# A gated recurrence in paired fp16 products: high and low state side by side in one 128-column matmul

## The diff under test

In the reset, update and candidate products the passes "high weight by high state" and "high weight by low state" become one: each high weight block is loaded once, and its matmul reads the high and the low state as 128 columns and writes two halves of a PSUM bank. The pass of the low weights comes first, and all 16 paired matmuls come behind the wait for the low part. VectorE reads the two halves in two operations, the second of which waits for the first. The attention product keeps its three passes.

```diff
-        ps_r, ps_z, ps_c = (psum("ps_" + n, [P, 2, KT, B])[:, 0] for n in "rzc")
+        pair_r, pair_z, pair_c = (psum("ps_" + n, [P, 2, KT, B]) for n in "rzc")
+        ps_r, ps_z, ps_c = pair_r[:, 0], pair_z[:, 0], pair_c[:, 0]
...
+            def paired_product(ps_pair, w, data, lo_ready, n, done):
+
+                def weight(wp, k, m):
+                    return wt[w][:, wp, k, m * P:(m + 1) * P]
+
+                for m in range(KT):
+                    for k in range(KT):
+                        pe.matmul(ps_pair[:, 0, m], weight(1, k, m), data[:, 0, k], start=m == 0 and k == 0, stop=False,
+                                  skip_group_check=True)
+                pe.wait_ge(lo_ready, n)
+                for m in range(KT):
+                    for k in range(KT):
+                        mm = pe.matmul(ps_pair[:, :, m], weight(0, k, m), data[:, :, k], start=False, stop=k == KT - 1,
+                                       skip_group_check=True)
+                mm.then_inc(done, 1)
...
-                step_product(ps_r, "u_r", last_state(g, s), h_ready, products(g, s), r_acc)
+                paired_product(pair_r, "u_r", last_state(g, s), h_ready, products(g, s), r_acc)
...
-                step_product(ps_z, "u_z", last_state(g, s), h_ready, products(g, s), z_acc)
+                paired_product(pair_z, "u_z", last_state(g, s), h_ready, products(g, s), z_acc)
...
-                step_product(ps_c, "u_h", rh_parts, rh_ready, products(g, s), c_acc)
+                paired_product(pair_c, "u_h", rh_parts, rh_ready, products(g, s), c_acc)
...
-            def add_projection(dst, ps_step, w, proj, g, s, acc_sem, done):
-
-                dve.wait_ge(acc_sem, products(g, s))
+            def add_projection(dst, ps_pair, w, proj, g, s, acc_sem, first_done, done):
+
+                n = products(g, s)
+                dve.wait_ge(acc_sem, n)
                 i = W16.index(w)
-                dve.scalar_tensor_tensor(dst, ps_step, unscale[:, i:i + 1], at_step(proj, s), ALU.mult, ALU.add)\
+                dve.scalar_tensor_tensor(dst, ps_pair[:, 0], unscale[:, i:i + 1], at_step(proj, s), ALU.mult, ALU.add)\
+                    .then_inc(first_done, 1)
+                dve.wait_ge(first_done, n)
+                dve.scalar_tensor_tensor(dst, ps_pair[:, 1], unscale[:, i:i + 1], dst, ALU.mult, ALU.add)\
                     .then_inc(done, 1)
```

More of the change, by code:

```diff
@@ L133, in gru_ffn_kernel @@
         taken = {n: sem(n + "_taken") for n in PRODUCTS}
+        r_half, z_half, c_half = sem("r_half"), sem("z_half"), sem("c_half")
         r_pre, z_pre, c_pre = sem("r_pre"), sem("z_pre"), sem("c_pre")
@@ L1214, in _ @@
         def _(dve):
-            def add_projection(dst, ps_step, w, proj, g, s, acc_sem, done):
-                dve.wait_ge(acc_sem, products(g, s))
+            def add_projection(dst, ps_pair, w, proj, g, s, acc_sem, first_done, done):
+                n = products(g, s)
+                dve.wait_ge(acc_sem, n)
                 i = W16.index(w)
-                dve.scalar_tensor_tensor(dst, ps_step, unscale[:, i:i + 1], at_step(proj, s), ALU.mult, ALU.add)\
+                dve.scalar_tensor_tensor(dst, ps_pair[:, 0], unscale[:, i:i + 1], at_step(proj, s), ALU.mult, ALU.add)\
+                    .then_inc(first_done, 1)
+                dve.wait_ge(first_done, n)
+                dve.scalar_tensor_tensor(dst, ps_pair[:, 1], unscale[:, i:i + 1], dst, ALU.mult, ALU.add)\
                     .then_inc(done, 1)
             def reset_pre(g, s):
-                add_projection(rg, ps_r, "u_r", rproj, g, s, r_acc, r_pre)
+                add_projection(rg, pair_r, "u_r", rproj, g, s, r_acc, r_half, r_pre)
             def reset_state(g, s):
@@ L1238, in update @@
             def update(g, s):
-                add_projection(zg, ps_z, "u_z", zproj, g, s, z_acc, z_pre)
+                add_projection(zg, pair_z, "u_z", zproj, g, s, z_acc, z_half, z_pre)
             def candidate_pre(g, s):
-                add_projection(hc, ps_c, "u_h", hproj, g, s, c_acc, c_pre)
+                add_projection(hc, pair_c, "u_h", hproj, g, s, c_acc, c_half, c_pre)
             def blend(g, s):
```

## The program it belongs to

```python
def step(h, xs):                      # 128 steps, h is (64, 512)
    xzt, xrt, xht = xs                # x @ W_z, x @ W_r, x @ W
    z = sigmoid(xzt + h @ U_z + vz)
    r = sigmoid(xrt + h @ U_r + vr)
    hh = tanh(xht + r * h @ U + vh)   # (r * h) @ U
    return (1.0 - z) * h + z * hh
x = x + cumsum(states @ attn_W.T + bias)          # over the 512 features
y = modulated(x)                                  # (x * ys) @ cond_weight * d
x = x + sigmoid(mix_r(y) @ W_r.T) * (relu(mix_k(y) @ W_k.T) ** 2 @ W_v.T)
```

## The kernel as it stood

| | before |
|---|---|
| time, median of 3 runs | 2020.42 us |
| profiled execution, its own time | 2020.19 us |
| span of that execution in the profile | 2018.2 us |
| PE busy | 1986.7 us (98%) |
| PE weight loads (PEld) busy | 1748.7 us (87%) |
| VectorE (DVE) busy | 1278.5 us (63%) |
| ScalarE (ACT) busy | 567.9 us (28%) |
| GpSimd (POOL) busy | 476.6 us (24%) |
| granted TensorE clock | 0.998 |

### Profiler output for the unedited kernel

How to read it: one execution, slowest core, us unless ns; L and a number is a source line. 1 busy time by engine, 2 the same in 40 slices (tenths; PEclk the granted TensorE clock), 3 DMA queues, 4 the chain that set the end, 5 groups by cost and what they waited for, 6 DMA issues and landing times.

```text
span 2018.2 us, 67589 instructions
## 1 busy us (share of the span) xinstructions
PE 1986.7 (98%) x29952; PEld 1748.7 (87%) x29952; DVE 1278.5 (63%) x2285; ACT 567.9 (28%) x1120; POOL 476.6 (24%) x454
## 2 busy tenths in 40 slices
PE   8999999999999999999999999999999999999999
PEld 8878888888888888888888888888888888888888
DVE  5777666565665757656666566656656566575765
ACT  3234133131321313223132231313313132131324
POOL 0112313122140321403214032231312214032142
PEclk9999999999999999999999999999999999999999
DMA  7222634435344352443434444253443534435332
GB/s 295 106 106 75 227 110 127 147 108 164 99 137 137 111 163 93 141 135 126 139 106 140 132 128 140 94 165 109 127 147 100 167 110 136 140 107 166 129 108 83
DMA packets 82763, 266.30 MB, mean 132 GB/s; under 512 B 9297, under 2 KB 10449, under 8 KB 80082
## 3 DMA queue, kind: packets, MB, share of 16 engines
q1 hardware_dynamic: 82514, 262.32, 40.3%
HBM read 232.93 MB, written 29.36 MB: 130 GB/s over the span
## 4 chain that ended last, share of the span: by engine, by line
PE 89%; DVE 7%; issue 2%; ACT 1%; DMA 0%; DVEq 0%; SPq 0%; ACTq 0%
PE ps L426 20%; PE ps L428 19%; PE ps L427 19%; PE ps_c L433 8%; PE ps_r L433 8%; PE ps_z L433 7%; PE ps_last L433 7%; DVE x_parts L1307 1%; DVE work L1219 1%; DVE yy L1357 0%; DVE rh_parts L1228 0%; DVE work L1247 0%; ACT work L812 0%; PE ps_z L717 0%; ACT work L822 0%
## 5 line engine op out<-in xcount | busy, mean ns | idle before, releaser
L426 PE MATMUL ps<-x_parts,home 128*128 128x512 f32 (+1 forms) x1088 | 418.8, 385 | 3.0 <-issue 2.9
L428 PE MATMUL ps<-x_parts,home 128*128 128x512 f32 (+1 forms) x1088 | 411.6, 378 | 0.0
L427 PE MATMUL ps<-x_parts,home 128*128 128x512 f32 (+1 forms) x1088 | 410.9, 378 | 0.0
L1161 POOL TENSOR_TENSOR work<-work 128x256 f32<-128x256 f32 x127 | 105.3, 829 | 1255.5 <-ACT work L812 1255.5
L812 ACT ACTIVATE work<-work 128x256 f32<-128x256 f32 x254 | 105.8, 417 | 867.8 <-DVE work L1219 867.8
L426 PEld LDWEIGHTS ps<-x_parts,home 128*128 128x128 f32 x1088 | 206.0, 189 | 38.9 <-issue 3.8
L428 PEld LDWEIGHTS ps<-x_parts,home 128*128 128x128 f32 x1088 | 205.7, 189 | 38.8
L427 PEld LDWEIGHTS ps<-x_parts,home 128*128 128x128 f32 x1088 | 206.2, 189 | 35.9
L433 PE MATMUL ps_c<-rh_parts,w_u_h 128*128 128x64 f16 x6096 | 202.5, 193 | 11.2 <-issue 10.1
L433 PEld LDWEIGHTS ps_c<-rh_parts,w_u_h 128*128 128x128 f16 x6096 | 187.7, 98 | 15.5 <-issue 12.1
L433 PEld LDWEIGHTS ps_r<-now_parts,w_u_r 128*128 128x128 f16 x5712 | 173.2, 98 | 31.1 <-issue 31.1
(11 more groups left out here) (150 smaller groups left out, 2903.0 us busy)
## 6 DMA issues: line engine op xcount, KB each, us to landing
home<-kept_cond SPq DMA_DIRECT2D x60, 512.0 KB, 4.7
home<-kept_key SPq DMA_DIRECT2D x60, 512.0 KB, 4.7
home<-kept_gate SPq DMA_DIRECT2D x60, 512.0 KB, 3.9
home<-kept_value SPq DMA_DIRECT2D x60, 512.0 KB, 3.8
home<-kept_w_r SPq DMA_DIRECT2D x56, 512.0 KB, 4.3
home<-kept_w_z SPq DMA_DIRECT2D x56, 512.0 KB, 4.7
raw<-x SPq DMA_DIRECT2D x64, 256.0 KB, 4.0
att<-x SPq DMA_DIRECT2D x60, 256.0 KB, 3.4
```

What stands on the lines that cost most here:

```text
L426: pe.matmul(ps_tile, w(0, k, m), data[:, 0, k], start=first, stop=False, **group)
L427: pe.matmul(ps_tile, w(0, k, m), data[:, 1, k], start=False, stop=False, **group)
L428: return pe.matmul(ps_tile, w(1, k, m), data[:, 0, k], start=False, stop=last, **group)
L1161: pool.tensor_tensor(kept, zg, state, ALU.mult).then_inc(zh_done, 1)
```

## Timing with the edit

Run time went up by 3.1%.

The changed kernel takes 2083.57 us (median of 4 runs, 2082.91 to 2084.62) against 2020.22 us of the kernel before beside it: ratio 1.0312, 95% interval 1.0295 to 1.0328. It is 63.4 us slower.

What follows compares the result with a forecast made beforehand. The prediction took TensorE to bound the kernel where the change acts. Shorter products save 16 us and issue gaps 1 or 2 us, waits give back 3 us: 2006 us, range 1997 to 2023.

Steps and rivals of the forecast that it cites:

- TensorE saves 0.042 us per product, 16 us in all.: In the reset, update and candidate products, 16 fixed matmul costs fall away: 0.042 us for each of 381 products, 16 us.
- One or two us less of short issue gaps.: On TensorE, 1 or 2 us less of short issue gaps, since the queue holds a third fewer instructions there.
- There is room on VectorE, since it is busy for 8.83 of 11.20 us in a full step.: On VectorE, three more operations per step, about 1.6 us together, have room: busy 8.83 of 11.20 us in fullest steps.
- A chain longer by 1.6 us just fits in 1.66 us, in the tightest step that I read, so 3 us come back as waits.: Low state to reset product: 1.6 us of added operations fits in 1.66 us of room; 3 us given back in waits.
- Strongest way to the other side: the operations queue up behind the wide tiles and the state comes too late, 0.25 us in each of 120 steps, 30 us.: VectorE's added operations queue behind wide tiles; state 0.25 us late in 120 steps, 30 us against 16: 2034 us; slower 0.12.

## Afterwards

### Why the prediction was wrong

The main cause of the slowdown is the second VectorE operation per product, which adds the low-state half to the sum. It makes the operands of later products come late, and TensorE waits for them. With TensorE's part of the change kept and that operation left out everywhere, the kernel took 2000.46 us, 23.5 us less than the kernel before on the same chip (2024.0 us); with the operation it takes 2083.57 us. Added to the old kernel alone, with its matmuls untouched, it cost 62.7 us (2086.65 us).

- *TensorE saves 0.042 us per product, 16 us in all.* Right: 16 paired matmuls took 0.89 us and a product 1.36 us, down from 1.40.
- *One or two us less of short issue gaps.* Wrong in size: the gaps before TensorE instructions that nothing in the profile explains came to 14.6 us of idle time before, and to 1.3 us in the changed kernel.
- *There is room on VectorE, since it is busy for 8.83 of 11.20 us in a full step.* Wrong: in the changed kernel the same step has VectorE busy for 10.29 of 12.64 us, and it still idles there, because it waits for ScalarE in the middle of its queue. The free 2.37 us weren't at the place where the new work arrived. The second operation in the update product alone, whose sum TensorE never waits for directly, cost 27.0 us: in the step read it moved what stands behind it in the queue by 0.53 us.
- *A chain longer by 1.6 us just fits in 1.66 us, in the tightest step that I read, so 3 us come back as waits.* This is the step that failed. It priced one chain, candidate sum to state to reset product, in one of the eight steps of a window. There the outcome was nearly as forecast, a wait of 0.15 us for the low part of the state, but by luck. The 1.66 us were read in a window where a gap in TensorE's stream had held it up by 0.6 us; in 11 of 14 windows the same step left 1.06 us. And the state came 1.15 us later (its high part was ready 0.30 us ahead, where it had been 1.45), not 1.6 us. Nor was this the tightest step of that chain. In the eighth the high part of the state was ready only 0.80 us ahead of the reset product, against 1.55 us in the step read, as means over the windows, and the changed kernel waited for it there in every steady window, 10.4 us in all. And the chain with the least room was another: reset sum to sigmoid to reset x state to candidate product. Before the change the high part of reset x state (VectorE writes the high fp16 part of an operand first, then the low one) was ready 1.13 to 1.21 us ahead in six steps of a window, 0.54 us ahead in the third and 0.14 us in the eighth, since in those two the reset sum queues behind wide tiles. The changed kernel waited 1.06 us and 0.96 us there for the high part, and TensorE idled 47.8 us at the candidate product in all, 13.6 us at the reset product and 6.2 us at wide matmuls (512 columns). The second operation in the reset product alone cost 49.7 us, in the candidate product alone 8.4 us.
- *Strongest way to the other side: the operations queue up behind the wide tiles and the state comes too late, 0.25 us in each of 120 steps, 30 us.* The mechanism was the right one, and it was given a chance of 0.12 only. The place was mostly wrong (candidate product more than reset product), and the size too small: 67.6 us of idle time in 134 waits, about 89 us with the 0.16 us that each costs beside it, three times as much, in a few steps of each window.

The new order of the matmuls, low weights first and then all that needs the low part, costs little alone and more in company. With 64-column matmuls and one VectorE operation it cost 3.3 us (2027.29 against 2024.0). But the second operations cost 62.7 us on the old order and 83.1 us on the new matmuls, which ask for the low part 0.47 us into a product, not 0.94. 23.2 us of the idle time of the changed kernel is for low parts, against 0.4 us when only the VectorE operation was added. That these waits are the difference fits the sizes; no run isolates it.

### What to carry to other kernels

Before an operation is moved onto an engine that looks a third idle, take every chain that comes back to the bounding engine, and read its margin in every step of the period and in more than one period, not in one step: here the candidate product's operand had 1.2 us to spare in six steps of eight and 0.14 us in one. Here that holds for the chain that was priced too: 1.55 us in the step read, 0.80 us in its tightest. Ask where the engine's idle time lies and what stands behind the new operation in its queue; an operation whose result TensorE never waits for directly cost 27 us, one that in some steps stands in front of an idle stretch 8 us. Joining matmuls that stream the same columns saves only a fixed cost for each pair, 2.8 ns here (two of 29.2 ns less one of 55.6 ns), so it pays only if the sum of the halves is free.

### What the runs showed of the hardware

Fewer and wider matmuls took away more than their fixed cost. In the kernel before, TensorE's stream had gaps of up to 1.3 us with no releaser, 14.6 us in 25 gaps, 17 of them (10.1 us) inside the candidate product; they stayed in every kernel with 48 matmuls in each product (14.2 us with the VectorE operation added, 11.2 us with only the order changed) and shrank to 0.8 to 1.3 us in those with 32. The instruction queue's row of the page fell with them, first before, then after:

```profile
q8 instruction: 236, 3.87, 0.8%
```

```profile
q8 instruction: 188, 3.08, 0.6%
```

That is 16.4 KB per packet in both. The Trainium skill, "Runtime: NRT & Kernel Launch", section "Instruction fetch mechanics", says that instructions are refilled by DMA in blocks of 16 KiB, 256 instructions each, which agrees, and that the cost of a block boundary is mostly hidden. TensorE's instructions in the two traces, 60407 and 48215, make 236 and 188 blocks of 256, as many as the packets. Here a stream of two instructions per 29 ns shows the boundaries at times. Counted along the traces, 57 of the 62 gaps in the three kernels with 48 matmuls per product stand at the same place of a block of 256 instructions (to within two instructions), and 54 of them behind a block that took 3.7 to 4.3 us; 139 other blocks as fast had no gap. In the five kernels with 32 matmuls per product the fastest block took 4.5 us, and no gap stands at a block's boundary. So the gaps go with the blocks, and not every fast block has one; no run changed the fetch itself.

Whether the scatter of the times has to do with these gaps stays open. The runs of the kernel before spread over 8.5 us (19 runs on one chip) and with only the order changed over 6.6 us (10 runs); with the VectorE operation added over 2.4 us (4 runs). The kernels with 32 matmuls per product spread over 0.3 to 2.7 us (4 to 10 runs each).
